# Cross attention: side work of a pair in pieces of one step each, output ahead of values

### What does this kernel compute?

```python
def _L0_xattn_ref(Q, K, V, Wq, bq, Wk, bk, Wv, bv, Wo, bo):   # Q: normed x; K = V: context; 8 x 256 x 128
    q = _split_heads(Q @ Wq.T + bq, 16)                       # 16 heads of 8
    k = _split_heads(K @ Wk.T + bk, 16)
    v = _split_heads(V @ Wv.T + bv, 16)
    score = jnp.einsum('bhqd,bhkd->bhqk', q, k) / jnp.sqrt(8.0)
    attn = jax.nn.softmax(score, axis=-1)                     # layer 1: masked by a running count first
    out = jnp.einsum('bhqk,bhkd->bhqd', attn, v)
    return out.transpose(0, 2, 1, 3).reshape(8, 256, 128) @ Wo.T + bo   # added to x
```

### What does the change do?

For the cross attentions (`rope` false) the side work is spread over more steps. The output of a finished pair goes first: its attention is turned in steps 5 and 6 of the next window (before: all in 8), output tiles are made one each in steps 8 to 11 (before: all in 10) and added in 12 (before 11). The next pair's values are projected one tile each in steps 13 to 16 and copied in 17 (before: projected in 6, copied in 7). The turn of the normed input is halved over steps 15 and 16 (before 14), the query projection over 18 and 19 (before 16), the key projection over 8 and 9 (before 8). What ScalarE and GpSimd do behind them moves by one step for keys (the last part in step 14) and by three for queries (the last part in step 24). `Place.job` now takes steps past the window's end. The self attention of layer 0 keeps its steps.

```diff
@@ -348,8 +348,8 @@
         self.n, self.t = divmod(tau, window)
 
     def job(self, t, ahead, first=0):
-        m = self.n + ahead
-        return m if self.t == t and first <= m < self.jobs else None
+        n, rest = divmod(self.tau - t, self.window)
+        return n + ahead if rest == 0 and first <= n + ahead < self.jobs else None
 
     def early(self, second, t):
         if self.tau == second:
@@ -382,6 +382,9 @@
     ROPE_BANKS = (BANK_A, BANK_B, BANK_M, BANK_M + 1)
     FIRST_V = BANK_T if rope else BANK_M
     KINDS = 2 if rope else 1
+    VALUES, VALUES_COPY = ((6, 6, 6, 6), 7) if rope else ((13, 14, 15, 16), 17)
+    ATT, ATT_COPY = ((8, 8), 9) if rope else ((5, 6), 7)
+    OUT, ADD = ((10, 10, 10, 10), 11) if rope else ((8, 9, 10, 11), 12)
     normed = C.take_normed()
     after = (lambda m: min(m, 2) + 1) if rope else (lambda m: (not normed) + (m == PAIRS - 1))
     with ExitStack() as ctx:
@@ -438,7 +441,7 @@
 
             eng.wait_ge(S("later_keys" if gp >= GP // 2 else "early_keys"), gp % (GP // 2) + 1)
 
-        places = [Place(tau, WINDOW, PAIRS) for tau in range(-WINDOW, SLOTS + 13)]
+        places = [Place(tau, WINDOW, PAIRS) for tau in range(-WINDOW, SLOTS + 14)]
 
         def rope_bank(m, n):
 
@@ -571,8 +574,8 @@
                               (third, 5, 18, 1), (rotate, 6, 19, 0), (first, 6, 19, 0), (remainder, 7, 20, 0),
                               (second, 7, 20, 0), (third, 8, 21, 0)]
                 else:
-                    stages = [(remainder, 3, 11, 1), (second, 4, 12, 1), (third, 5, 13, 1),
-                              (remainder, 7, 19, 0), (second, 8, 20, 0), (third, 9, 21, 0)]
+                    stages = [(remainder, 3, 12, 1), (second, 4, 13, 1), (third, 5, 14, 1),
+                              (remainder, 7, 22, 0), (second, 8, 23, 0), (third, 9, 24, 0)]
                 for p in places:
                     for stage, second_pair, t, n in stages:
                         m = p.early(second_pair, t)
@@ -608,7 +611,7 @@
                             x3 = xp(m).rearrange("p (t d) -> p t d", d=D)
                             g.tensor_tensor(x3, x3, bcast(w("bo"), 1, [P, PT, D]), ALU.add).then_inc(S("bo_added"), 1)
                     else:
-                        m = p.job(12, -1)
+                        m = p.job(ADD + 1, -1)
                         if m is not None:
                             g.wait_ge(S("added"), m + 1)
                             beside_maximum(p)
@@ -833,12 +836,12 @@
                         v.tensor_tensor(rows_of(s)[:, :, :, AUG], whole(s), rows_of(s)[:, :, :, AUG + 1],
                                         ALU.subtract).then_inc(S("maxs_ready"), 1)
                     if not rope:
-                        m = p.job(7, 1, 1)
+                        m = p.job(VALUES_COPY, 1, 1)
                         if m is not None:
                             if m >= 2:
                                 v.wait_ge(S("pv_ready"), 2 * GROUPS * (m - 1))
                             values(m)
-                    m = p.job(11, -1)
+                    m = p.job(ADD, -1)
                     if m is not None:
                         v.wait_ge(S("out_ready"), m + 1)
                         if rope:
@@ -965,29 +968,29 @@
                             m = p.job(2 + t, 1, 2)
                             if m is not None:
                                 centre(m, t, 0, xn[:, m * PT + t, :], "xn_kept")
-                        m = p.job(7, 1, 1)
+                        m = p.job(VALUES_COPY, 1, 1)
                         if m is not None:
                             if m >= 2:
                                 a.wait_ge(S("pv_ready"), 2 * GROUPS * (m - 1))
                             values(m)
                     else:
-                        m = p.early(3, 15)
+                        m = p.early(3, 17)
                         if m is not None:
                             turned_in(m)
                         for t in range(PT):
-                            m = p.early(t // 2 - 1, 10 + t)
+                            m = p.early(t // 2 - 1, 11 + t)
                             if m is not None:
                                 if t == 0:
                                     a.wait_ge(S("xnT_ps"), m)
                                 centre(m, t, 0, xn[:, t, :], "xn_ready")
-                        for n, second_pair, t in ((1, 1, 9), (0, 5, 17)):
+                        for n, second_pair, t in ((1, 1, 10), (0, 5, 20)):
                             m = p.early(second_pair, t)
                             if m is not None:
                                 whole(m, n)
                             m = p.early(second_pair + 1, t + 1)
                             if m is not None:
                                 first(m, n)
-                    m = p.job(9, -1)
+                    m = p.job(ATT_COPY, -1)
                     if m is not None:
                         a.wait_ge(S("attT_ps"), m + 1)
                         a.activation(attT[:, :], ps[:, BANK_B, :], ACT.Copy).then_inc(S("attT_ready"), 1)
@@ -1144,35 +1147,42 @@
                     if t == PT - 1:
                         mm.then_inc(S("v_proj"), 1)
 
-                def turn_normed(m):
-
-                    for t in range(PT):
+                def turn_normed(m, tiles=range(PT)):
+
+                    for t in tiles:
                         pe.wait_ge(S("xn_ready"), PT * m + t + 1)
                         mm = pe.transpose(ps[:, BANK_A, t * P:(t + 1) * P], hn[:, t, :], C.ident)
-                    mm.then_inc(S("xnT_ps"), 1)
+                    if t == PT - 1:
+                        mm.then_inc(S("xnT_ps"), 1)
+
+                def project_half(i, wt, src, done):
+                    cols = slice(i * SEQ, (i + 1) * SEQ)
+                    mm = pe.matmul(ps[:, BANK_A, cols], w(wt), src[:, cols], start=True, stop=True)
+                    if i:
+                        mm.then_inc(S(done), 1)
 
                 def beside(p):
 
-                    m = p.job(6, 1, 1)
-                    if m is not None:
+                    for i in range(PT):
+                        m = p.job(VALUES[i], 1, 1)
+                        if m is None:
+                            continue
+                        if i:
+                            yield project_values(m, BANK_B, [i])
+                            continue
                         if m == 1:
                             pe.wait_ge(S("q_ready"), GP)
                         else:
                             pe.wait_ge(S("v_ready"), m)
-                        if m >= 3:
-                            pe.wait_ge(S("added"), m - 2)
-                        project_values(m, BANK_B, range(0, 2))
-                        yield
-                        yield project_values(m, BANK_B, range(2, PT))
-                    m = p.early(None, 12) if rope else p.early(2, 14)
-                    if m is not None:
-                        if rope:
+                        before = m - (2 if rope else 1)
+                        if before > 0:
+                            pe.wait_ge(S("added"), before)
+                        yield project_values(m, BANK_B, [0])
+                    if rope:
+                        m = p.early(None, 12)
+                        if m is not None:
                             pe.wait_ge(S("rotated"), 4 * m)
-                        else:
-                            pe.wait_ge(S("q_full"), m)
-                            pe.wait_ge(S("k_full"), m + 1)
-                        yield turn_normed(m)
-                    if rope:
+                            yield turn_normed(m)
                         for n, wt in enumerate(ROPE_WEIGHTS):
                             m = p.early(n, 13 + n)
                             if m is not None:
@@ -1184,31 +1194,58 @@
                                         pe.wait_ge(S("q_ready"), 1)
                                 yield project(m, BANK_A, wt, hT[:, :], "qk_proj")
                     else:
-                        m = p.early(4, 16)
-                        if m is not None:
-                            pe.wait_ge(S("hT_ready"), m + 1)
-                            yield project(m, BANK_A, "wq", hT[:, :], "q_proj")
-                        m = p.early(0, 8)
-                        if m is not None:
-                            pe.wait_ge(S("q_full"), m)
-                            if m == 1:
-                                pe.wait_ge(S("q_ready"), 1)
-                            yield project(m, BANK_A, "wk", kvT(m), "k_proj")
-                    m = p.job(8, -1)
-                    if m is not None:
-                        pe.wait_ge(S("normalised"), 2 * GROUPS * (m + 1))
-                        if m + 2 < PAIRS:
-                            pe.wait_ge(S("v_ready"), m + 3)
-                        for t in range(PT):
+                        for i in range(2):
+                            m = p.early(2, 15 + i)
+                            if m is not None:
```

(56 more changed lines are left out.)

### Where does the old version spend its time?

How to read it: one execution, slowest core, us unless ns; L and a number is a source line. 1 busy time by engine, 2 the same in 40 slices (tenths; PEclk the granted TensorE clock), 3 DMA queues, 4 the chain that set the end, 5 groups by cost and what they waited for, 6 DMA issues and landing times. The chain is left out here.

```text
span 1834.7 us, 31839 instructions
## 1 busy us (share of the span) xinstructions
PE 1388.5 (76%) x10614; PEld 859.6 (47%) x10630; DVE 1235.9 (67%) x4823; ACT 920.4 (50%) x2002; POOL 337.9 (18%) x360
## 2 busy tenths in 40 slices
PE   5897978872874768895455799999983995777874
PEld 2454434441763543442234456666653883443442
DVE  7888368865336768887666677677764224657887
ACT  4654357641322336655622577777751442136666
POOL 3320022112524124400021000000002333303100
PEclk9999999985996879997567799999995997679997
DMA  3230014211561012310010000000003672003300
GB/s 126 55 53 2 0 22 54 36 35 48 164 125 40 12 52 49 51 25 20 1 59 1 12 7 7 12 7 7 1 2 110 186 203 59 23 18 49 55 4 24
DMA packets 59362, 83.42 MB, mean 45 GB/s; under 512 B 8065, under 2 KB 46209, under 8 KB 58689
## 3 DMA queue, kind: packets, MB, share of 16 engines
q1 hardware_dynamic: 54208, 71.15, 15.7%
q0 software_dynamic: 4992, 10.23, 3.0%
HBM read 51.18 MB, written 9.18 MB: 33 GB/s over the span
## 5 line engine op out<-in xcount | busy, mean ns | idle before, releaser
L873 ACT ACTIVATE L_xattn_probs<-ps 128x1024 f32<-128x1024 f32 x192 | 196.5, 1024 | 73.7 <-PE ps L1066 68.9
L714 DVE TENSOR_REDUCE maxs<-ps 128x4 f32<-128x1024 f32 x128 | 156.5, 1222 | 29.7 <-PE ps L1042 29.6
L3467 ACT ACTIVATE wide_pr<-wide_sc,wide_nm 128x256 f32<-128x256 f32 x256 | 127.0, 497 | 13.3 <-DVE wide_nm L3395 12.7
L1543 POOL DMA_INDIRECT moe_xs<-normed,moe_table x92 | 87.1, 947 | 156.7 <-PE ps L1573 73.9
L1042 PE MATMUL ps<-keys,L_xattn_qs 64*128 64x256 bf16 x768 | 75.3, 274 | 53.5 <-DVE maxs L714 33.3
L1082 PE MATMUL ps<-L_xattn_probs,values 128*32 128x256 f32 x1536 | 102.8, 385 | 0.0
L708 DVE CUSTOM_DVE_ANT_0 L_xattn_masked_scores<-ps,L_xattn_maskQ 128x256 bf16<-128x256 f32 x256 | 93.1, 420 | 14.1 <-PE ps L1042 14.1
L3390 DVE COPY wide_prT<-ps 128x512 f32<-128x512 f32 x64 | 44.3, 692 | 84.5 <-PE ps L3508 84.4
L3365 DVE CUSTOM_DVE_ANT_0 wide_sc<-ps,wide_mask 128x256 f32<-128x256 f32 x256 | 93.2, 419 | 3.3 <-PE ps L3493 2.2
L1972 DVE SCALAR_TENSOR_TENSOR moe_z_sb<-ps,moe_wt,moe_a_sb 128x256 f32<-128x256 f32 x46 | 22.3, 484 | 93.4 <-ACT moe_a_sb L2003 78.5
L708 DVE CUSTOM_DVE_ANT_0 L_attn_masked_scores<-ps,L_attn_maskQ 128x128 bf16<-128x128 f32 (+1 forms) x256 | 76.0, 353 | 7.6 <-PE ps L1042 7.2
(11 more groups left out here) (625 smaller groups left out, 3604.9 us busy)
## 6 DMA issues: line engine op xcount, KB each, us to landing
moe_wt<-in_packed_experts SPq DMA_DIRECT2D x23, 707.0 KB
moe_wt<-in_packed_experts SPq DMA_DIRECT2D x23, 384.0 KB
keys<-L_xattn_k_parts SPq DMA_DIRECT2D x108, 64.0 KB
L_xattn_qs<-L_xattn_q_parts SPq DMA_DIRECT2D x108, 64.0 KB
expert_out<-moe_y SPq DMA_DIRECT2D x46, 128.0 KB
weights<-in_packed_L_xattn SPq DMA_DIRECT2D x2, 1316.0 KB, 7.2
keys<-L_attn_k_parts SPq DMA_DIRECT2D x36, 64.0 KB
L_attn_qs<-L_attn_q_parts SPq DMA_DIRECT2D x36, 64.0 KB
```

What stands on the lines that cost most here:

```text
L714: v.tensor_reduce(nm, ps[:, BANK_M:BANK_M + 2, :].rearrange("p j (t n) -> p j t n", t=2), AX.X, ALU.max, negate=True).then_inc(S("m_used"), 1)
L873: a.activation(probs[:, s % RING, :, :, :].rearrange("p j t n -> p j (t n)"), ps[:, BANK_P:BANK_P + 2, :], ACT.Exp, scale=HD ** -0.5)\
L1543: g.indirect_dma_start(self.xs[:, j % BUFS, h * P:(h + 1) * P], None, C.normed, bass.IndirectOffsetOnAxis(self.table[:, n:n + 1], 0))\
L3467: ins = a.activation(pr[:, s % 3, j, qt, :], sc[:, s % 2, j, qt, :], ACT.Exp, bias=nm[:, s % 2, n:n + 1], accum_out=sums[:, s % 2, n:n + 1])
```

### What were the times without the change?

| what | value |
|---|---|
| median time | 1826.79 us |
| the profiled execution | 1836.73 us, span 1834.7 us |
| TensorE, VectorE, ScalarE, GpSimd busy | 76%, 67%, 50%, 18% of the span |
| stretch 1655 to 1790 us (cross attention of layer 3): TensorE, VectorE, ScalarE busy | 108.91, 110.74, 89.01 us of 135 |
| granted TensorE clock in 1655 to 1790, 690 to 860 and 250 to 420 us | 1.00, 0.97, 0.93 |
| exponential of a step on ScalarE (L873) | 1.02 us |
| maximum of a step on VectorE (L714) | 1.22 us |
| copy of values, addition of the output on VectorE (L686, L852) | 0.68 us each |
| load of a pair's queries (12 DMAs), issue in layer 3 | 1696.86 to 1705.54, 1730.79 to 1738.62 us |

### What did the forecast say?

Bound: alternating intervals, 1.87 us TensorE's own, 1.72 us set by VectorE's maximum. Per cross attention, 12 us of bursts less 6 for pieces, 0.5 at step 9, 1.8 cover leaves about 3.7; 11 in all: 1816 us, range 1807 to 1824.

### What happened to the run time?

The kernel needs nearly the same time, 0.22% less.

The changed kernel takes 1822.09 us (median of 20 runs), the kernel before 1824.11 us beside it (20 runs): a ratio of 0.9978, with a 95% interval of 0.9968 to 0.9989. The medians are 2.0 us apart; the ratio stands for about 4 us, and its interval for 2.0 to 5.8 us. The forecast was 11 us less.

A forecast was written before the change was run, and what follows sets the result against it.

The forecast's parts named there:

- side work cut into pieces: Cross attentions: every second piece lands in an interval with 0.54 us of slack; bursts cost about 12 us per attention, pieces 6.
- half a microsecond: Step 9 of the cross attentions: key projection and output piece together exceed the slack, 0.5 us in all.
- the later landing of the queries: Queries complete three steps later, about 5.4 us; missing by 3 us in two windows per attention loses 18 us, about 1834 us.
- one price for three attentions: The three cross attentions: each gains about 3.7 us, 11 us in all.
- lost cover: VectorE's value copies and output additions lose TensorE's bursts as cover: six charged 0.3 us each, 1.8 us per cross attention.
- The output's addition: VectorE's addition of the output, done during a TensorE burst before: charged 0.3 us each once exposed.
- a gain on the output burst: Three outputs per cross attention, burst priced at about 1.2 us each; pieces in full intervals still cost half.
- The copies of the values: VectorE's copy of values, done during a TensorE burst before: charged 0.3 us each once exposed.

### Why was the prediction wrong?

The change cuts TensorE's side work in the cross attentions into pieces of one step. I forecast 1816 us, 11 us less than the 1826.79 us of the first three runs of the kernel before. Measured were 1822.09 us against 1824.11 for that kernel over 20 runs, a ratio of 0.9978 (0.9968 to 0.9989), some 2 to 6 us less. That the time still fell within the stated 1807 to 1824 us owes 2.7 us to the kernel before, which was that much faster than the three runs had it; it says nothing for the sum.

**What was right.** The loop has one interval of 1.87 us that TensorE fills and one of 1.72 us that VectorE's maximum sets, and side work cut into pieces is hidden in the second: in the unmasked layers these intervals stayed 1.72 us with a quarter or a half in them, and 1.73 us with one of each, where I had charged half a microsecond. In the masked layer this held less well: one of each made 2.17 us of 1.96. The time went down, and the later landing of the queries, feared as the way to a slower kernel, cost nothing: the first scores of the third and fourth pair show no such wait in the changed kernel.

**The step that failed: one price for three attentions, with too little taken off for lost cover.** The forecast took the intervals of layer 3, got 3.7 us per cross attention and multiplied by three. From first to last scores the traces gave 1.7 us in layer 0, nothing in layer 1 (153.58 us against 153.38; windows two to four 108.61 in both) and 1.7 us in layer 3. Here a window is the 16 steps of one of the four pairs, and an interval the time from one step's scores on TensorE to the next.

- *Cover.* Main cause: side work on TensorE had hidden VectorE's own side work, and with the bursts cut up that work came to light. The output's addition (0.68 us) had run behind the output burst; now it delays the next maximum, and the step that holds it is 2.44 us or more where 1.94 was its length. With the addition moved off VectorE that step fell back to 1.94 us in the third and fourth windows of layers 0 and 3, and by 4.5 to 4.8 us over all nine windows with an output, while in the kernel before the same move shortened no interval of windows two to four by more than 0.1 us. With the output in one burst again and all else as changed, the third and fourth windows were within 0.2 us of those with pieces (28.41 against 28.50 us for the last one of layer 3) and the kernel took 1821.02 us, a ratio to the kernel before of 0.9983 against 0.9978. I had named this loss but charged 0.3 us for each addition; it was 0.5 us in layers 0 and 3 and 0.4 to 0.7 in layer 1. Against it stood a gain on the output burst, 0.81 us over the plain interval, of which the pieces kept 0.39: both together came to nothing or slightly less, where the forecast had 0.4 us of gain per attention.
- *Two side works priced alike or not at all.* The copies of the values, charged 0.3 us each as well, cost at most 0.2 us in layers 0 and 3. On the other hand ScalarE's copy of the keys, one step later than before, holds up the exponential and with it TensorE in step 12 of the first two windows: 2.37 us where 1.87 was its length, for which the forecast had nothing. With that copy, the centring beside it and the projections back in their steps the first window had 1.87 us there again.
- *Layer 1.* There VectorE also makes the running counts of the mask, in step 16 of a window. VectorE's timeline of the changed kernel, third window:

```profile
752.00 0.08 DVE L711 DVE_READ_ACCUMULATOR2_ANT maxs<- 128x1 f32 x1
...
752.53 0.68 DVE L671 TENSOR_TENSOR_SCAN L_xattn_idx<-L_xattn_bndf,const 128x256 f32<-128x256 f32 x1
...
753.23 0.64 DVE L671 TENSOR_TENSOR_SCAN L_xattn_idx<-L_xattn_bndf,const 128x256 f32<-128x256 f32 x1
...
753.97 0.42 DVE L711 CUSTOM_DVE_ANT_0 L_xattn_masked_scores<-ps,L_xattn_maskQ 128x256 bf16<-128x256 f32 x1
```

and of the kernel before:

```profile
765.40 0.08 DVE L708 DVE_READ_ACCUMULATOR2_ANT maxs<- 128x1 f32 x1
...
765.93 0.68 DVE L668 TENSOR_TENSOR_SCAN L_xattn_idx<-L_xattn_bndf,const 128x256 f32<-128x256 f32 x1
...
766.63 0.64 DVE L668 TENSOR_TENSOR_SCAN L_xattn_idx<-L_xattn_bndf,const 128x256 f32<-128x256 f32 x1
```

The cast and the two scans set this interval: 3.37 us with the whole query projection in it before, 3.36 us without it after. The projection had been free. Now its first half, in step 18, makes the interval there 2.73 us where 2.21 was its length, and the copy of the values (0.68 us), which now comes in step 17, makes that one 2.25 where 1.96 was: 0.8 us given away in each of the second and third windows. With the projections put back in one piece and in their steps of before the third window was no better (37.33 against 37.23 us), since another stall came in, so the 0.8 us is read from the trace and not recovered by a run.
- *The first window.* In layers 0 and 3 it ends when the second pair's keys and queries are loaded, and the change leaves that pair's own projections whole and in their steps, so the load starts no sooner. In layer 0 the wait for it grew from 1.30 to 2.56 us and the window stayed at 40.0 us, so all that was saved in it was lost. The same first window took 37.41 us in layer 3 when the load happened to run faster, in two runs with the same code up to there, against 39.34. The forecast had looked at the load of later pairs only.

The rest is TensorE's granted clock. In layer 3 of the changed kernel the second window has 1.4 us, in one interval of 3.72 us, for a fall of it. The trace there (stretch, length, busy times of the engines, and behind POOL's the granted clock, the DMA share and GB/s):

```profile
1664.00:1667.00 3.00, 1.58 (x16) 1.21 (x16) 1.21 (x2) 0.99 (x1) 0.00 (x0) 0.97 0.02 4
1667.00:1671.00 4.00, 3.93 (x34) 2.21 (x36) 2.88 (x9) 1.12 (x3) 0.00 (x0) 0.59 0.16 41
1671.00:1674.00 3.00, 2.42 (x28) 1.30 (x28) 2.74 (x6) 2.42 (x4) 0.75 (x1) 1.00 0.58 73
```

Of the two levels, 1.2 and 2.4 GHz, it ran at the lower for most of these 4 us. TensorE had idled 1.86 us for the load just before. This is not a single accident: the changed kernel and the runs that edit it have six such waits of 1.86 to 2.56 us at the end of the first window, and five were followed by a fall in the second window that cost 1.0 to 1.4 us; the sixth, of 2.56 us in layer 0 of the changed kernel, was followed by a clock of 1.00. The kernel before and its edited copy have four waits of 1.29 to 1.67 us there, and the four remaining first windows of the changed loop end with 0.51 us or less; no fall in the second window followed any of these eight. So the change, which lets TensorE reach the load sooner and wait longer, probably pays for it with the clock as well; no run tested this alone, and what it costs in the mean of the timed runs is open. The fall in the first window of layer 1 (1.25 us) is another matter, as an edited copy of the kernel before shows one at the same place.

Without the fall, layer 3 would have gained 3.1 us, near the 3.7 forecast, though 1.0 of it stands in the first window, whose end the load sets. From these figures an estimate can be made of where the 7.9 us between the forecast 11.1 and the 3.2 of the traces went: 2.6 us to the output and its addition in the three attentions, 1.6 us to the rest of layer 1, 0.9 us to the first window of layer 0, and 2.6 us to the two falls of the clock in the profiled execution.

### What carries over to other kernels?

In a loop where two engines take turns at being the limit, a burst on one is the cover of the other's side work: before a burst is spread, list what the other engine does in its shadow, and price both together, for the gain on one is often the exposure of the other. Read the price in every stage that runs the code, not in one, as a mask or an extra scan changes which engine ends the interval. And ask of each stretch whether a load ends it, since then what is saved inside it only becomes a longer wait.

### What did the runs show of the hardware?

A GpSimd operation can hold a small VectorE operation for its whole length. With the last two bf16 parts of the second pair's keys made in step 3 and not in 4 and 5, two of VectorE's 128x4 operations, of 0.16 and 0.17 us elsewhere, stood beside GpSimd's (start, length):

```profile
259.37 1.16 POOL L538 TENSOR_TENSOR L_xattn_rest<-L_xattn_full,L_xattn_k_parts 128x512 f32<-128x512 f32 x1 [14.81 <-ACT L_xattn_k_parts L916]
259.47 1.07 DVE L217 SCALAR_TENSOR_TENSOR rstd<-newton_a,rstd 128x4 f32<-128x4 f32 x1
...
262.39 1.09 POOL L612 TENSOR_TENSOR x<-x,weights 128x512 f32<-128x512 f32 x1
262.48 1.03 DVE L836 TENSOR_TENSOR maxs<-maxs 128x4 bf16<-128x4 f32 x1
```

The first pair stands in the changed kernel too (at 258.20 and 258.31 us); the second is new and delays the next maximum. With the projections put back in one piece, the bias addition and the maximum's remainder, 0.17 us elsewhere, met in layer 1:

```profile
772.03 1.09 POOL L612 TENSOR_TENSOR x<-x,weights 128x512 f32<-128x512 f32 x1
772.06 1.09 DVE L836 TENSOR_TENSOR maxs<-maxs 128x4 bf16<-128x4 f32 x1
```

Each pair ends together: at 260.53 and 260.54, at 263.48 and 263.51, and at 773.12 and 773.15 us. The Trainium skill, in "SBUF — State Buffer", section "SBUF: two separate sides", says that the port pair that both engines share is an exclusive lock, held for the whole instruction by whichever starts first, and that a VectorE operation with two SBUF inputs needs it against a GpSimd operation that reads SBUF. The traces agree: the three VectorE operations have both inputs in SBUF, started 0.10, 0.09 and 0.03 us after GpSimd's, and took 1.07, 1.03 and 1.09 us. So it matters in which step a GpSimd stage stands, even where GpSimd idles 80% of the time.

The SBUF to SBUF load of the second pair (24 DMAs) ran at two rates in its second half, about 75 GB/s in most traces and about 100 GB/s in layer 3 of two, with the same code and the same DMAs. What sets the rate was not found.
